# Moving the last expert's weight conversions ahead of the routed tiles, and splitting and advancing the loads of the shared down product

### What does this kernel compute?

```python
x = x + attention(layernorm(x))        # 32 query heads, 8 kv heads, D = 2048, plus a memory term
h = layernorm(x)
shared = (silu(h @ s_gate_w + s_gate_b) * (h @ s_up_w + s_up_b)) @ s_down_w + s_down_b   # width 2816
top2 of softmax(h @ router_w.T), normalised                                           # 8 experts
moe = sum over the two experts e of a token: w_e * ((silu(h @ gate_w[e]) * (h @ up_w[e])) @ down_w[e])   # width 1408
out = x + moe + shared
```

### What does the change do?

All 96 conversion units are done before the routed tiles: one in every attention group, two in eight of them (72 in all), and 24 beside the shared product, with none at c = 10 to 13. Both halves of a unit are issued without waiting for one another. At c = 10 to 13 the first down weights are loaded in quarters. The first four residual blocks and the first bias quarter get memory of their own (`x2e` in the place of the shared weights of even chunks, `sdb0` beside it), loaded when chunk 20 is done; the next four blocks are loaded when the last up product is done, ahead of the whole bias. Pieces 1 and 2 of the first routed tile are loaded after the first 16 steps of the down product, after `sdn0`.

```diff
+SDN_AT = 10
+SDQ = SC * 512 // 4
+    x2e = Region(nc, R1 + 32768).sb("x2e", [P, 4 * 512], F32)
+    sdb0 = Region(nc, sd0.off).sb("sdb0", [P, 512], F32)
...
# SyncE's queue
-        sy.wait_ge(s_u, len(SEQ))
-        sy.dma_start(sdbB[:, :], sdb_d.to_broadcast([P, D])).then_inc(s_sdb, 16)
         for b in range(NB):
             sy.wait_ge(s_x2[b], 64)
+        sy.wait_ge(s_rt, 2)
+        sy.wait_ge(s_u, SGU_FREE[SC - 2])
+        sy.dma_start(sdb0[:, :], sdb_d[:, 0:512].to_broadcast([P, 512])).then_inc(s_sdb0, 16)
+        for d in range(4):
+            sy.dma_start(x2e[:, 512 * d:512 * (d + 1)], x2_r[P * d:P * (d + 1), 0:512]).then_inc(s_x2e, 16)
...
-        for d in range(4):
+        sy.wait_ge(s_u, len(SEQ))
+        for d in range(4, 8):
             load_x2s(d)
+        sy.dma_start(sdbB[:, :], sdb_d.to_broadcast([P, D])).then_inc(s_sdb, 16)
...
# GpSimd's queue
-        def convert(u, whole):
-            for i in range(2):
+        def convert(u):
+            for h in range(2):
                 if u >= 1:
-                    g.wait_ge(s_cv[i], 16 * u)
-            for h in range(2):
-                if h == 1 and not whole:
-                    g.wait_ge(s_cv[0], 16 * (u + 1))
+                    g.wait_ge(s_cv[h], 16 * u)
                 r = P * u + 64 * h
                 g.dma_start(ew_b[r:r + 64, :], ew_d[r:r + 64, :]).then_inc(s_cv[h], 16)
...
         for G in range(NB * NP):
-            turn = G % 4 != 3 or 16 <= G < 40
-            if oc < KC or turn:
-                g.wait_ge(s_pv, NT * G + 1)
+            g.wait_ge(s_pv, NT * G + 1)
...
-            if turn:
-                convert(done, False)
+            for _ in range(2 if G % 6 == 0 and 12 <= G < 60 else 1):
+                convert(done)
                 done += 1
...
         for c in range(2, SC):
             load_sgu(c)
-            for _ in range(2 if c % 2 else 1):
-                if done < LATE:
-                    convert(done, True)
-                    done += 1
+            for _ in range(0 if SDN_AT <= c < SDN_AT + 4 else 1 + c % 2):
+                convert(done)
+                done += 1
...
-            if c == 10:
-                g.wait_ge(s_x2[3], 64)
-                g.dma_start(sdn0[:, :], sdn_d[0]).then_inc(s_sdn[0], 16)
+            if SDN_AT <= c < SDN_AT + 4:
+                if c == SDN_AT:
+                    g.wait_ge(s_x2[3], 64)
+                lo, hi = SDQ * (c - SDN_AT), SDQ * (c - SDN_AT + 1)
+                g.dma_start(sdn0[:, lo:hi], sdn_d[0, :, lo:hi]).then_inc(s_sdq, 16)
...
         g.wait_ge(s_h, len(SEQ))
-        for c in range(3):
-            load_piece(0, c)
+        load_piece(0, 0)
         g.wait_ge(s_d, NT)
         g.dma_start(sdn0[:, :], sdn_d[2]).then_inc(s_sdn[0], 16)
+        g.wait_ge(s_o, NT)
+        load_piece(0, 1)
+        load_piece(0, 2)
...
         for j in range(NJ):
-            if j == NT - 1:
-                for i in range(2):
-                    g.wait_ge(s_cv[i], 16 * UNITS)
             for c in range(NPC):
-                if c == 6 and LATE + j < UNITS:
-                    convert(LATE + j, True)
                 if j + 1 < NJ:
                     load_piece(j + 1, c)
...
# VectorE, shared down product
-        v.wait_ge(s_sdb, 16)
+        v.wait_ge(s_sdb0, 16)
+        v.wait_ge(s_x2e, 64)
         for d in range(4 * NT):
...
-            v.wait_ge(s_x2s[d % 4], 16 * (d // 4 + 1))
-            own.mark(v.tensor_tensor(xi, xi, sdbB[:, 512 * dc:512 * (dc + 1)], ALU.add))
+            if d >= 4:
+                v.wait_ge(s_x2s[d % 4], 16 * (d // 4))
+            if d == NT:
+                v.wait_ge(s_sdb, 16)
+            own.mark(v.tensor_tensor(xi, xi, sdb0[:, :] if dc == 0 else sdbB[:, 512 * dc:512 * (dc + 1)], ALU.add))
```

More of the change, by code:

```diff
@@ L42 @@
 SKIP = float(1 << 20)
-LATE = (NE - 1) * NPC
 ROWS = S + P
+SDN_AT = 10
+SDQ = SC * 512 // 4
 class Own:
@@ L353, in build_program @@
     s_sdn = [sem(f"s_sdn{i}") for i in range(2)]
+    s_sdq, s_x2e, s_sdb0 = sem("s_sdq"), sem("s_x2e"), sem("s_sdb0")
     s_g, s_u, s_sil, s_h = sem("s_g"), sem("s_u"), sem("s_sil"), sem("s_h")
@@ L438, in sync_prog @@
         sy.dma_start(tabs[:, :], tab_r.rearrange("(p c) w -> p (c w)", p=P)).then_inc(s_tabl, 16)
-        sy.wait_ge(s_u, len(SEQ))
-        sy.dma_start(sdbB[:, :], sdb_d.to_broadcast([P, D])).then_inc(s_sdb, 16)
         for b in range(NB):
             sy.wait_ge(s_x2[b], 64)
+        sy.wait_ge(s_rt, 2)
[3 more added lines that the diff above has]
+            sy.dma_start(x2e[:, 512 * d:512 * (d + 1)], x2_r[P * d:P * (d + 1), 0:512]).then_inc(s_x2e, 16)
         def load_x2s(d):
             dc, t = d // NT, d % NT
-            if d >= 4:
+            if d >= 8:
                 sy.wait_ge(s_o, d - 3)
@@ L458, in sync_prog @@
                          osb[:, 512 * (d % 4):512 * (d % 4 + 1)]).then_inc(s_ost[d % 4], 16)
-            if d + 4 < 4 * NT:
+            if 8 <= d + 4 < 4 * NT:
                 load_x2s(d + 4)
@@ L560, in pool_prog @@
                         placed += 1
-            if c == 10:
-                g.wait_ge(s_x2[3], 64)
-                g.dma_start(sdn0[:, :], sdn_d[0]).then_inc(s_sdn[0], 16)
+            if SDN_AT <= c < SDN_AT + 4:
[3 more added lines that the diff above has]
+                g.dma_start(sdn0[:, lo:hi], sdn_d[0, :, lo:hi]).then_inc(s_sdq, 16)
         g.wait_ge(s_u, len(SEQ))
         g.dma_start(sdn1[:, :], sdn_d[1]).then_inc(s_sdn[1], 16)
-        assert done == LATE and placed == 2 * NT
+        assert done == UNITS and placed == 2 * NT
         for i in range(2):
-            g.wait_ge(s_cv[i], 16 * LATE)
+            g.wait_ge(s_cv[i], 16 * UNITS)
         g.wait_ge(s_rt, 2)
@@ L581, in load_piece @@
             g.indirect_dma_start(
-                out=piece(c), out_offset=None, in_=ew_b if j >= NT else ew_b[0:P * LATE, :],
+                out=piece(c), out_offset=None, in_=ew_b,
                 in_offset=bass.IndirectOffsetOnAxis(ap=gidx[:, NPC * j + c:NPC * j + c + 1], axis=0),
@@ L889, in tensor_prog @@
             if tt == 0:
-                t.wait_ge(s_sdn[dc % 2], 16 * (dc // 2 + 1))
+                if dc == 0:
+                    t.wait_ge(s_sdq, 64)
+                else:
+                    t.wait_ge(s_sdn[dc % 2], 16 if dc < 3 else 32)
             if d >= 2:
@@ L1400, in vector_prog @@
             shared_h(k)
-        v.wait_ge(s_sdb, 16)
+        v.wait_ge(s_sdb0, 16)
+        v.wait_ge(s_x2e, 64)
         for d in range(4 * NT):
             dc = d // NT
-            xi, oi = x2s[:, 512 * (d % 4):512 * (d % 4 + 1)], osb[:, 512 * (d % 4):512 * (d % 4 + 1)]
-            v.wait_ge(s_x2s[d % 4], 16 * (d // 4 + 1))
-            own.mark(v.tensor_tensor(xi, xi, sdbB[:, 512 * dc:512 * (dc + 1)], ALU.add))
+            xi = (x2e if d < 4 else x2s)[:, 512 * (d % 4):512 * (d % 4 + 1)]
+            oi = osb[:, 512 * (d % 4):512 * (d % 4 + 1)]
+            if d >= 4:
[3 more added lines that the diff above has]
+            own.mark(v.tensor_tensor(xi, xi, sdb0[:, :] if dc == 0 else sdbB[:, 512 * dc:512 * (dc + 1)], ALU.add))
             v.wait_ge(s_d, d + 1)
```

### What did one profiled run look like?

One profiled execution on the slowest core, in us unless ns is written; L12 is line 12 of the kernel. 1 busy time (PEld: TensorE's weight loads), 2 busy tenths in 40 slices (PEclk: granted clock), 3 DMA queues, 4 the chain that ended last, 5 costly groups with the idle time before them and its releaser, 6 DMA issues.

```text
span 3468.3 us, 66283 instructions; the slowest of 8 cores (3430.6 to 3468.3 us)
## 1 busy us (share of the span) xinstructions
PE 3228.1 (93%) x24709; PEld 1701.5 (49%) x25043; DVE 926.5 (27%) x2210; ACT 1244.3 (36%) x1544; POOL 725.9 (21%) x834
## 2 busy tenths in 40 slices
PE   6999999999999899999998999897979999999998
PEld 3444444444444444444443444464545656556564
DVE  4333354354354341110111222111111111111111
ACT  2389999999999910100100000010100101111010
POOL 1000000000000000112000000453534444444442
PEclk9999999999999999999999999999999999999999
DMA  9577777777777668899986553769888383683822
GB/s 216 134 143 128 154 149 154 151 147 154 155 147 145 109 142 113 116 118 117 123 123 157 149 143 127 209 134 232 176 193 253 56 255 94 200 254 56 255 49 44
DMA packets 142339, 517.97 MB, mean 149 GB/s; under 512 B 67280, under 2 KB 67792, under 8 KB 108752
## 3 DMA queue, kind: packets, MB, share of 16 engines
q0 software_dynamic: 94944, 386.19, 57.3%
q1 hardware_dynamic: 47088, 127.53, 13.1%
HBM read 1152.52 MB, written 230.24 MB: 399 GB/s over the span
## 4 chain that ended last, share of the span: by engine, by line
PE 58%; DMA 21%; ACT 12%; issue 4%; DVE 2%; POOL 1%; ACTq 0%; SPq 0%; DVEq 0%; POOLq 0%
PE psS L938 16%; ACT pb L1054 11%; DMA ew<-ew_b,gidx 10%; PE psS L851 9%; PE psV L949 9%; DMA ew_b<-ew 7%; PE psV L895 7%; PE psS L727 5%; PE psV L742 5%; PE psQ L776 2%; DMA x2s<-x_r 2%; PE psS L677 1%; ACT eb L1043 1%; PE psJ L760 1%; DVE stat L1124 1%
## 5 line engine op out<-in xcount | busy, mean ns | idle before, releaser
L1054 ACT ACTIVATE pb<-psS 128x1024 bf16<-128x1024 f32 x1024 | 968.5, 1040 | 30.0 <-PE psS L727 18.5
L938 PE MATMUL psS<-ew,xgT 128*128 128x352 bf16 x4992 | 770.5, 314 | 48.4 <-DMA ew<-ew_b,gidx 46.9
L938 PEld LDWEIGHTS psS<-ew,xgT 128*128 128x128 bf16 x4992 | 485.7, 98 | 308.9 <-issue 52.9
L851 PE MATMUL psS<-xlnT,sgu_sb 128*128 128x512 bf16 x2757 | 610.4, 381 | 20.5 <-DMA sgu_sb<-sgu 14.7
L581 POOL DMA_INDIRECT ew<-ew_b,gidx x468 | 466.3, 996 | 708.9 <-PE psS L938 316.6
L1087 ACT ACTIVATE sl<-psS 128x352 bf16<-128x352 f32 x156 | 72.2, 463 | 1102.4 <-PE psS L938 1102.4
L851 PEld LDWEIGHTS psS<-xlnT,sgu_sb 128*128 128x128 bf16 x2816 | 275.8, 98 | 352.9 <-issue 25.2
L727 PE MATMUL psS<-qT,kT 64*128 64x512 bf16 x2048 | 400.2, 386 | 49.3 <-ACT pb L1054 29.5
L742 PE MATMUL psV<-va,pb 128*128 128x65 bf16 x8192 | 430.3, 194 | 6.9 <-issue 3.7
L742 PEld LDWEIGHTS psV<-va,pb 128*128 128x128 bf16 x8192 | 311.6, 97 | 240.5 <-issue 225.5
L949 PE MATMUL psV<-ew,hT 128*128 128x512 bf16 x1677 | 389.3, 384 | 30.4 <-DMA ew<-ew_b,gidx 24.1
(11 more groups left out here) (149 smaller groups left out, 1780.5 us busy)
## 6 DMA issues: line engine op xcount, KB each, us to landing
ew_b<-ew POOLq DMA_DIRECT2D x192, 704.0 KB, 10.0
xb<-x SPq DMA_DIRECT2D x32, 1024.0 KB, 11.5
wqr<-wq_b SPq DMA_DIRECT2D x120, 256.0 KB, 6.1
sgu_sb<-sgu POOLq DMA_DIRECT2D x22, 1024.0 KB, 18.3
x_r<-xb SPq DMA_DIRECT2D x16, 1024.0 KB, 10.2
x2s<-x_r SPq DMA_DIRECT2D x64, 256.0 KB, 3.6
out<-osb SPq DMA_DIRECT2D x64, 256.0 KB, 2.5
sdn<-sdn POOLq DMA_DIRECT2D x4, 2816.0 KB, 23.1
```

The costliest lines, as they stand in the source:

```text
L851: ins = t.matmul(ps, sgu[:, o:o + P], xln(tb, kc, 0, 512), start=(kc == 0), stop=(kc == KC - 1))
L938: ins = t.matmul(psS[:, o:o + GC], xgT(j)[:, P * kc:P * (kc + 1)], w[:, GC * kc:GC * (kc + 1)], start=(kc == 0), stop=(kc == KC - 1))
L1054: own.mark(s.activation(pb[:, 1024 * (it % 3):1024 * (it % 3 + 1)], psS[:, 1024 * (it % 2):1024 * (it % 2 + 1)], AF.Exp, scale=SCALE), s_ex)
```

### What were the times without the change?

| | |
|---|---|
| time, median of 3 runs | 3493.64 us (3486.59 to 3796.89) |
| profiled execution, its own time | 3469.86 us |
| its span, slowest core (all cores) | 3468.3 us (3430.6 to 3468.3) |
| TensorE busy | 3228.1 us, 93% of the span |
| ScalarE busy | 1244.3 us, 36% |
| GpSimd busy | 725.9 us, 21% |
| DMA share, 490 to 890 us (attention, one conversion a group) | 0.77 |
| DMA share, 890 to 1260 us (attention, mostly three in four groups) | 0.69 |
| DMA share, 1500 to 1870 us (shared gate and up) | 0.85 |
| DMA share, 1870 to 2180 us (shared down) | 0.51 |
| DMA share, 2320 to 2440 us (routed, first change of expert) | 0.95, granted clock 0.93 |
| DMA share, 2720 to 3460 us (routed, no conversions) | 0.53, granted clock 0.99 |

### What did the forecast say?

TensorE was taken to set the pace in all three stages touched, stopping only for late transfers. Terms 14 + 11 + 42 - 5 = 62 us, from 3493.6 to 3432 us, range 3405 to 3464.

### What happened to the run time?

The kernel now needs 5.3% more time.

The changed kernel takes 3678.9 us (median of 6 runs) against 3486.1 us for the kernel before in the same series: 1.053 times the time before, 95% interval 1.0487 to 1.0573. It is 5.3% slower, where 1.8% faster was forecast. Some executions of any of these kernels (two of the six after, one of the six before) run slower on four or more cores at a lower granted clock: medians here are of all executions, ratios and intervals, and the microseconds worked out from them, of the others alone. The profiled execution took 3656.69 us; its slowest core has a span of 3655.1 us.

The account below looks back on a forecast made before the run.

Parts of the forecast that it names:

- 14 us gained at the start of the shared down product: Shared down product: with first four row blocks and first bias quarter loaded early, most of TensorE's 16.0 us wait goes.
- 11 us on the shared weights: Shared gate and up product: down weights in quarters, without conversions around them, gain 11 of 14.7 us of weight waits.
- 42 us at the first two changes of expert: Routed tiles: without conversions these changes, losing 27.4 and 25.4 us, should cost 5.5 us each, clock included.
- 5 us lost in attention: Attention: 72 conversions in place of 54; DMA share 0.77, no weight load holds TensorE, doubled groups may delay some.
- slower side: Attention: doubled conversions fill DMA queues, query weights come late; 18 more cost 180 us, giving 3612 us; chance 0.04.

### Why was the prediction wrong?

The prediction summed four terms: 14 us gained at the start of the shared down product, 11 us on the shared weights, 42 us at the first two changes of expert, and 5 us lost in attention. The gains came, 45 us in place of 67 over the three stages. The loss in attention was 229 us, and 224 of the 246 us by which the sum missed are its.

**Main cause.** In attention the weights of the query projection come late, and TensorE stands still for them: 150 us on the mean of the cores (none before), and attention ends at 1446 us instead of 1217. All of TensorE's idle time in attention grew by 184 us (from 45 to 229); the remaining 45 us are slower running, at a granted clock of 0.91 on the mean in place of 1.00. The late weights are brought about by two parts of the change together. The halves of a conversion unit are issued together and each waits only for the same half of the unit before, so that with work in hand two are always in flight; and there is more work in hand than attention can take in, 72 units instead of 54, with two units in eight of the 64 groups. With the changed kernel's 72 units and groups but one half in flight at a time, attention ended at 1217 us, as before (the kernel still took 3631.9 us, since GpSimd then issued the shared weights 184 us late; 72 units fitted beside attention in none of the ways tried). With only the old wait between units put back (a unit starts when both halves of the one before have landed) it ended at 1285 us. With the rolling waits alone on the old 54 units it ended at 1268 us, and with 64 units and no doubled group at 1308 us. No single part gives the 229 us; rolling waits and backlog together do.

**The step that failed** is the sentence "The DMA share in attention is 0.77 at one conversion a group, and no weight load holds TensorE there", from which 5 us were taken. The share was read as room for 23% more, and the change brought a third more units. It was the share of a stream that kept one half in flight. How close that stream was to its limit stood in GpSimd's own waits of the kernel before (core 0, 200 to 1300 us):

```profile
POOL ew_b L509 <- DMA ew_b<-ew: 664.9, 76, 14.4
POOL ew_b L509 <- PE psV L742: 229.0, 26, 18.2
```

Of the 108 halves 76 waited for the half before them, and only 26 for TensorE's next group. With 72 units and one half at a time a unit took 17.2 us, and a group of attention takes about 16 us. So even one unit in each of the 64 groups would fill the time, and the doubled groups could only make a queue. The prediction also read past the changed waits in the conversion function: it spoke of the number of units and of doubled groups only. (It also had TensorE setting the pace in attention by itself; the chain of the kernel before puts 43% of 200 to 620 us and 32% of 620 to 1040 us on ScalarE's exponentials, which the miss does not hang on.) Its slower side named this place (the doubled groups fill the queues, the query weights come late) and gave 3612 us and little chance; this is the mechanism that the runs showed, but for the rolling waits, and it cost more than the 180 us put on it; the chance of 4% was far too low.

**The late query weights.** A load of them took 6.1 us at the median and at most 15.1 us before. After, it took up to 45.9 us on the slowest core. The buffers for them hold three half columns, reloaded as they come free, which hides two half columns of about 8 us each. Attention has no other reserve: once TensorE stops, ScalarE's exponentials stop too (261 us of idle time before them, 30 before the change), and the granted clock falls. In the first long stop it was 0.60 between 360 and 380 us, where 1 is the 2.4 GHz level and 0.5 that of 1.2 GHz, and 0.90 to 0.92 over attention of core 0, where it had been 1.00. The products of the query projection took 401 ns on the mean of the slowest core, before 380 ns.

**Bytes did not go faster.** Core 0 of the kernel before and of the changed one, 400 to 800 and 800 to 1200 us (busy time and instructions of TensorE, granted clock, DMA share, GB/s):

```profile
400.00:800.00 400.00, 377.13 (x4646) 1.00 0.76 149
800.00:1200.00 400.00, 371.02 (x4677) 1.00 0.74 142
```

```profile
400.00:800.00 400.00, 324.97 (x3778) 0.91 0.91 145
800.00:1200.00 400.00, 322.80 (x3734) 0.90 0.90 145
```

The DMA engines were busy for 0.91 and 0.90 of the time in place of 0.76 and 0.74, and moved the same 145 GB/s. With a second half in flight the same bytes took more of the engines' time, so packets took longer. A unit took 17.2 us with halves one after the other, 16.8 us with halves together, and 15.9 us rolling (eight halves issued from 354.46 to 410.20 us, while TensorE mostly stood). The Trainium skill, DMA: Bandwidth & Descriptors, in "Rules for kernel authors", says of two transfers to disjoint partition halves that one should not bother: they serialize, since both are spread over the same 16 DMA engines. These runs agree for another kind of halves, rows moved within DRAM: 16.8 us together, 17.2 us one after the other.

**Start of the down product**, forecast 14 us gained. The stage got 9 us shorter on the mean. TensorE's wait for the first results fell from 16.0 to 9.4 us on core 0, and from 12 to 6 us on the mean: the term had been priced from core 0, whose wait was the longest. What is left is not what the prediction had named (the next four residual blocks "may be a few us late"). The fifth block was there when VectorE took it up at 2095.45, and VectorE then stood until a store of results had landed (core 0 after):

```profile
2095.45 0.68 DVE L1416 TENSOR_TENSOR x2s<-x2s,sdb 128x512 f32<-128x512 f32 x1
2104.86 0.69 DVE L1421 TENSOR_TENSOR osb<-psV,x2s 128x512 f32<-128x512 f32 x1 [8.73 <-DMA out<-osb]
```

The first store was issued at 2081.37, behind four residual blocks and the whole bias in SyncE's queue, and landed 23.3 us later; the median of the 64 stores of core 0 is 3.3 us. **Shared weights**, forecast 11 us: the stage got 10 us shorter on the mean. The waits were 14.7 us on core 0 and 8 us on the mean, and are gone on every core. These two changes alone, with all conversions left as before, made the kernel 0.9964 times as long (0.9950 to 0.9978), which is 13 us, for 25 forecast.

**Changes of expert**, forecast 42 us. On core 0 the first two lost 5.4 us in place of 52.8, a gain of 47 us. On the mean of the cores, the twelve tiles after the first, which hold these two changes on every core, lost 11 us in place of 53, a gain of 42 us as forecast (a tile is timed from its first gate and up product to that of the next, and its loss is what it takes above 30.2 us). Yet the routed stage got only 26 us shorter, from 1261 to 1235 us: from the fifteenth tile on, where neither kernel converts, the tiles lost 37 us in place of 17. Core 0 does not show it (20 and 19 us), core 7 does (42 and 17 us). In the runs that change the conversions those tiles lost 16 to 31 us, in no order that follows the change (17 us with the old wait between units put back), and what makes them differ was not followed. The stage as a whole took 1215 to 1235 us in the four kernels that did all conversions beforehand and 1255 to 1268 us in the four that left twelve units in it and whose profile had no disturbed core.

**What stays open.** The runs show which waits and how much backlog make the query weights late. Which part of the memory path makes packets of one queue take longer when two transfers of the other are in flight (the DMA engines or the DRAM behind them) was not tried. With halves together and 54 units attention lost 34 us with only 3 us of waits named as waits for query weights: 22 us stand as short waits for which the profile names no one, the rest mostly as slower running at a granted clock of 0.98. This was not followed. The kernels with 72 units and either old wait put back rest on one undisturbed execution each.

### What carries over to other kernels?

A DMA share below 1 (0.77 here) need not be room for more work: look at how long the transfers of one stream take back to back, and whether its issuer already waits for its own transfers. When a tight loop lives on small loads, pace background transfers by their own completion with one in flight: there the loop waited 5 us for its weights. Issued in pairs with a common wait they gained 2% in pace and cost 68 us of attention, and in rolling pairs 229 us. And when a change rewrites a helper's waits beside its schedule, price the waits as a change of its own.

### What did the runs show of the hardware?

- Two halves of a conversion in flight in place of one raised the DMA share in attention from 0.75 to 0.90 with the bytes a second the same (145 and 142 GB/s on core 0, 200 to 1240 us).
- It matters how two transfers are kept in flight: with 72 units, a common wait between units left 19 us of waits for query weights, rolling waits 150 us, though a unit took 16.8 us in the one and 15.9 us (in a stop of TensorE) in the other.
- Taking twelve conversions out of the routed tiles brought the first two changes of expert of core 0 from 52.8 to 5.4 us of loss, and the twelve tiles that hold them from 53 to 11 us on the mean of the cores. On core 0 tiles with a conversion and no change of expert kept to 30.2 us, but for the two right after a change (33.2 and 32.4 us), so the two cost time where they meet.
- A store of 256 KB, 3.3 us from issue to landing at the median, took 23.3 us behind 2 MB of loads in the same queue (start of the down product, core 0 of the changed kernel).
